# Layer-2 attention passes: four node-sum additions a chunk move from VectorE to TensorE and ScalarE

## The edit

In the layer-2 passes the last four of the eight sums of a chunk (those of half `2 * d + 1`) are no longer added by VectorE. TensorE accumulates a third product onto the two of the pair, identity times the node tile `acc`, so that PSUM holds the new node sum; ScalarE copies it back over the node tile. The accumulation of one sum waits until all earlier sums are stored, by either engine. The products of the next sum may be issued ahead of it. The first four sums of a chunk stay with VectorE. The layer-1 pass, which uses the same function with `dot=False`, keeps its order.

```diff
@@ -1194,22 +1194,12 @@
                     fold(2 * f)
                 if chunk(c):
                     links(c)
-                if chunk(d):
-                    tiles = e.node_tiles(nc, dve, 2 * d + 1)
-                    add(8 * d + 4, tiles[0])
                 if chunk(f):
                     multiply(4 * f + 2)
-                if chunk(d):
-                    add(8 * d + 5, tiles[1])
                 if chunk(c):
                     lower(c)
-                if chunk(d):
-                    add(8 * d + 6, tiles[2])
                 if chunk(f):
                     multiply(4 * f + 3)
-                if chunk(d):
-                    add(8 * d + 7, tiles[3])
-                if chunk(f):
                     fold(2 * f + 1)
                 if chunk(c):
                     weigh(2 * c, 0)
@@ -1326,6 +1316,35 @@
                     pe.wait_ge(weighed, 2 * s + n // 2 + 1)
                     e.add_pair(nc, pe, 4 * s + n, sums, stored, summed, first, width)
 
+            held = {}
+
+            def pairs_on_sums(s, numbers):
+                pe.wait_ge(copied, copies * (s + 1))
+                pe.wait_ge(e.hotted, s + 1)
+                if s not in held:
+                    held[s] = e.node_tiles(nc, pe, s)
+                nodes = held[s]
+
+                def products(n):
+                    p = 4 * s + n
+                    pe.wait_ge(weighed, 2 * s + n // 2 + 1)
+                    after(pe, stored, p - len(sums) + 1)
+                    for i in range(2):
+                        nc.tensor.matmul(sums[p % len(sums)][:, 0:width], e.hot[s % 2][:, 2 * n + i, :],
+                                         e.half(s)[:, 2 * n + i, first:first + width], start=(i == 0), stop=False)
+
+                def sums_so_far(n):
+                    p = 4 * s + n
+                    after(pe, stored, p)
+                    nc.tensor.matmul(sums[p % len(sums)][:, 0:width], k.ident[:, :], flat_tile(acc, nodes[n]),
+                                     start=False, stop=True).then_inc(summed, 1)
+
+                for at, n in enumerate(numbers):
+                    products(n)
+                    if at:
+                        sums_so_far(numbers[at - 1])
+                sums_so_far(numbers[-1])
+
             def step_dot(f):
                 c, d = f - 1, f - 2
                 if chunk(c):
@@ -1333,17 +1352,17 @@
                 if chunk(f):
                     expand(4 * f + 1)
                 if chunk(d):
-                    pairs(2 * d + 1, (0, 1))
+                    pairs_on_sums(2 * d + 1, (0, 1))
                 if chunk(c):
                     send(c)
                 if chunk(d):
-                    pairs(2 * d + 1, (2,))
+                    pairs_on_sums(2 * d + 1, (2,))
                 if chunk(f):
                     expand(4 * f + 2)
                 if chunk(c):
                     spread(c)
                 if chunk(d):
-                    pairs(2 * d + 1, (3,))
+                    pairs_on_sums(2 * d + 1, (3,))
                 if chunk(f):
                     expand(4 * f + 3)
                 if chunk(c):
@@ -1416,22 +1435,55 @@
                 shrink(nc.scalar.activation(drop[:, 1:2], drop[:, 0:1], ACT.Exp, scale=-1.0))
                 nc.scalar.activation(shape[:, :], k.ident[0:8, 0:8], ACT.Copy, scale=drop[:, 1:2]).then_inc(shaped, 1)
 
+            held = {}
+
+            def keep(s, numbers):
+                if s not in held:
+                    held[s] = e.node_tiles(nc, act, s)
+                nodes = held[s]
+                for n in numbers:
+                    p = 4 * s + n
+                    act.wait_ge(summed, p + 1)
+                    nc.scalar.activation(flat_tile(acc, nodes[n]), sums[p % len(sums)][:, 0:width], ACT.Copy).then_inc(stored, 1)
+
+            def step_dot(f):
+                c, d = f - 1, f - 2
+                if chunk(c):
+                    pick(c)
+                if chunk(d):
+                    keep(2 * d + 1, (0, 1))
+                if chunk(c):
+                    e.mark_by_act(nc, act, 2 * c, summed)
+                    form(c)
+                if chunk(d):
+                    keep(2 * d + 1, (2,))
+                e.spot(nc, act, 2 * f + 2, expanded)
+                if chunk(d):
+                    keep(2 * d + 1, (3,))
+                if chunk(c):
+                    act.wait_ge(lowered, c + 1)
+                    nc.scalar.activation(raised_t[:, :], raised_t[:, :], ACT.Exp).then_inc(raised, 1)
+                    place(c)
+                if chunk(c):
+                    e.mark_by_act(nc, act, 2 * c + 1, summed)
+                e.spot(nc, act, 2 * f + 3, expanded)
+
             e.spot(nc, act, 0, expanded)
             e.spot(nc, act, 1, expanded)
+            if dot:
+                for f in range(CHUNKS + 2):
+                    step_dot(f)
+                return
             for f in range(CHUNKS + 1):
                 c = f - 1
                 if chunk(c):
                     pick(c)
-                    if dot:
-                        e.mark_by_act(nc, act, 2 * c, summed)
                     form(c)
                 e.spot(nc, act, 2 * f + 2, expanded)
                 if chunk(c):
                     act.wait_ge(lowered, c + 1)
                     nc.scalar.activation(raised_t[:, :], raised_t[:, :], ACT.Exp).then_inc(raised, 1)
                     place(c)
-                    if dot:
-                        e.mark_by_act(nc, act, 2 * c + 1, summed)
                 e.spot(nc, act, 2 * f + 3, expanded)
```

## The computation

```python
for l in range(L):
    xn = _layernorm(h, ln1_g[l], ln1_b[l])
    q = (xn @ wq[l] + bq[l]).reshape(n, H, DH)
    k = (xn @ wk[l] + bk[l]).reshape(n, H, DH)
    v = (xn @ wv[l] + bv[l]).reshape(n, H, DH)
    scores = jnp.einsum('ehd,ehd->eh', q[dst], k[src]) * scale
    m = jax.ops.segment_max(scores, dst, num_segments=n)
    ex = jnp.exp(scores - m[dst])
    z = jax.ops.segment_sum(ex, dst, num_segments=n)
    attn = ex / z[dst]
    agg = jax.ops.segment_sum(attn[:, :, None] * v[src], dst, num_segments=n)
    ...
```

## Baseline

| what | value |
|---|---|
| median of 3 runs | 5209.9 us |
| profiled execution: own time, span in the trace | 5222.9 us, 5221.1 us |
| granted TensorE clock, whole span | 0.822 |
| busy in the span | TensorE 74%, VectorE 66%, ScalarE 36%, GpSimd 58% |
| first layer-2 pass, by its multiplications | about 2515 to 3140 us |
| second layer-2 pass | about 3475 to 4115 us |
| busy in 3700 to 3800 us (second pass) | TensorE 85.46, VectorE 92.55, ScalarE 66.17, GpSimd 71.39 us of 100; granted clock 0.93 |

### One profiled run, no edit

How to read it: one execution, slowest core, us unless ns; L and a number is a source line. 1 busy time by engine, 2 the same in 40 slices (tenths; PEclk the granted TensorE clock), 3 DMA queues, 4 the chain that set the end, 5 groups by cost and what they waited for, 6 DMA issues and landing times. The chain is left out here.

```text
span 5221.1 us, 60063 instructions
## 1 busy us (share of the span) xinstructions
PE 3858.9 (74%) x16731; PEld 2957.0 (57%) x16731; DVE 3452.5 (66%) x6698; ACT 1886.8 (36%) x3980; POOL 3023.2 (58%) x3023
## 2 busy tenths in 40 slices
PE   0666667776498788866788887988888799855553
PEld 0566356665144666653566666866666586544443
DVE  8998845555687666667699996658999743222224
ACT  0000622222386333325466663436666443200001
POOL 2686767776777777740477771127777321077772
PEclk9755866666799787778899998998999899977776
DMA  1243144444201544442677773137777611233334
GB/s 49 45 97 81 25 123 132 133 131 82 60 3 22 141 130 128 134 87 91 190 230 228 223 215 89 42 115 224 225 223 233 165 64 75 108 105 105 105 105 67
DMA packets 281736, 630.51 MB, mean 121 GB/s; under 512 B 71564, under 2 KB 126192, under 8 KB 278256
## 3 DMA queue, kind: packets, MB, share of 16 engines
q0 software_dynamic: 159168, 436.21, 32.2%
q1 hardware_dynamic: 122288, 190.89, 11.4%
HBM read 560.35 MB, written 65.91 MB: 120 GB/s over the span
## 5 line engine op out<-in xcount | busy, mean ns | idle before, releaser
L1020 PE MATMUL edge_sums<-edge_rows,edge_hot 128*128 128x272 f32 (+2 forms) x3712 | 1248.4, 502 | 591.4 <-issue 253.1
L1020 PEld LDWEIGHTS edge_sums<-edge_rows,edge_hot 128*128 128x128 f32 x3712 | 916.7, 255 | 849.6 <-issue 499.5
L953 POOL DMA_INDIRECT edge_rows<-kv_rows,dst_index x928 | 880.1, 948 | 627.2 <-issue 258.9
L1030 DVE TENSOR_TENSOR l_acc<-l_acc,edge_sums 128x272 f32 (+2 forms) x928 | 394.5, 425 | 456.4 <-PE edge_sums L1020 435.0
L953 POOL DMA_INDIRECT edge_rows<-rel_rows,dst_other_index x464 | 439.6, 947 | 234.4 <-issue 137.5
L953 POOL DMA_INDIRECT begun_rows<-xl_rows,dst_index x464 | 444.1, 957 | 186.7 <-issue 132.6
L953 POOL DMA_INDIRECT edge_rows<-rows,src_index x464 | 439.5, 947 | 163.0 <-issue 131.7
L208 POOL DMA_INDIRECT table_src<-src_src_stage_all x333 | 415.2, 1247 | 155.0 <-issue 100.0
L1284 PE MATMUL edge_own_rows<-dst_x,edge_hot_t 128*128 x1856 | 461.7, 393 | 31.9 <-ACT edge_hot_t L984 21.0
L1284 PEld LDWEIGHTS edge_own_rows<-dst_x,edge_hot_t 128*128 128x128 f32 x1856 | 352.9, 195 | 93.5 <-issue 36.5
L1030 DVE TENSOR_TENSOR last_acc<-last_acc,edge_sums 128x256 f32 x232 | 97.8, 421 | 429.6 <-PE edge_sums L1020 429.4
(11 more groups left out here) (454 smaller groups left out, 6924.3 us busy)
## 6 DMA issues: line engine op xcount, KB each, us to landing
edge_where<-local_dst SPq DMA_DIRECT2D x174, 256.0 KB, 3.8
dst_rank_keys<-in_dst SPq DMA_DIRECT2D x85, 312.5 KB, 3.4
rel_rows<-nodes_out SPq DMA_DIRECT2D x25, 1024.0 KB, 3.8
edge_where<-local_src SPq DMA_DIRECT2D x58, 256.0 KB, 3.4
edge_rows<-kv_rows,dst_index POOLq DMA_INDIRECT x928, 3.9
kv_rows<-nodes_out SPq DMA_DIRECT2D x50, 260.0 KB, 2.0
edge_rows<-rows,src_index POOLq DMA_INDIRECT x464, 2.8
begun_rows<-xl_rows,dst_index POOLq DMA_INDIRECT x464, 2.9
```

Source lines behind the costliest of these rows:

```text
L953: pool.indirect_dma_start(out=self.rows[:, h * U + b, 0:self.width], out_offset=None, in_=self.source[:, :], in_offset=bass.IndirectOffset ...
L1020: last = nc.tensor.matmul(sums[p % len(sums)][:, 0:width], self.hot[s % 2][:, 2 * (p % 4) + i, :], self.half(s)[:, 2 * (p % 4) + i, first: ...
L1030: nc.vector.tensor_tensor(into, into, sums[p % len(sums)][:, 0:width], ALU.add).then_inc(stored, 1)
```

## On the chip

New time over old: 1.0300, so slower.

The changed kernel takes 5376.46 us against 5222.88 us for the kernel before (medians of 8 runs each): 153.6 us more, ratio 1.0300 with a 95% interval of 1.0281 to 1.0320. The forecast was 5350 us, slower, with a range of 5280 to 5420 us.

What follows compares the result with a forecast made beforehand. The prediction took a chunk to be bound by TensorE (about 11 us) and then VectorE (9 us) in turn; new products and waits, less VectorE's saving, gave about +2.5 us a chunk, +145 us over 58 chunks: 5350 us, range 5280 to 5420.

Steps and rivals of the forecast that it cites:

- VectorE is busiest but doesn't bound the chunk alone: Layer-2 chunk: the 20.1 us cycle is about 11 us of TensorE, then 9 us of VectorE, each waiting for the other.
- VectorE's saving is mostly used up by the later expansion: Of 1.7 us taken from VectorE, at most 1.3 us were on the path; delay of the next expansion eats that up.
- 0.6 was put down: Term of -0.6 us a chunk in the forecast's sum, the only one with a minus sign.
- Three products ahead of the second expansion, 1.5 us: Three of TensorE's four new products, 0.5 us each, fall ahead of the expansion VectorE waits for: +1.5 us a chunk.
- The second product's wait, 0.7 us: On TensorE, the second new product waits for ScalarE's copy of the first: 0.5 us, 0.7 us with the handover.
- The fourth product and its wait, 0.5 + 0.4 us: Fourth product (0.5 us) and its wait for a copy behind eight mask instructions (0 to 0.9 us) delay the next expansion.
- The sum, +2.5 us a chunk: Per chunk: +1.5 + 0.7 + 0.5 + 0.4 - 0.6 = about +2.5 us; 58 chunks give +145 us.
- The strongest way to the other side, VectorE alone sets the pace, 5135 us: Chunks shrink until gathers limit them, 20.0 against 21.3 us: about 75 us back; faster by over 0.5% had chance 0.08.
- slack: TensorE already having slack in some chunks was to make the +145 us a little less.

## Review

### Why the forecast held, and where its sum was off

**The main cause.** The change lengthens the stretch of TensorE that VectorE waits for. At full clock a chunk of a layer-2 pass grew from 20.10 to 23.35 us. About 1.4 us of the 3.25 us are the new products themselves: with just these added to the kernel before (at 256 instead of 272 columns), and nothing new to wait for, a chunk took 21.52 us and the kernel 5269.87 us. The other 1.9 us are the two waits for ScalarE's copy ahead of the second and the fourth new product: with the products kept and only the waits gone, a chunk took 21.47 us and the kernel 5238.15 us instead of 5376.46. A smaller part is given back because the falls of TensorE's clock cost less than before: with the clock held at full in both kernels the change costs 169 us, so that is about 15 us of the 34 us between 58 x 3.25 = 188 us and the measured 154 us. The other 19 us lie mostly at the ends of the two passes, where an interval grows by only 1.4 to 1.8 us.

**VectorE is busiest but doesn't bound the chunk alone: right.** It was 92% busy, and it lost 1.7 us of work a chunk. With the additions gone from VectorE, the copies on ScalarE and no new product on TensorE, the kernel took 5188.82 us, only 28 us or 0.5 us a chunk less than the kernel before beside it (5216.99 us). The idle time said so beforehand: in 300 us, 14 chunks, VectorE waited 23 times for TensorE's expansion.

**VectorE's saving is mostly used up by the later expansion: right.** The stretch from the third expansion to the next sums, which VectorE sets, shrank by 0.48 us (0.6 was put down). The forecast gave no working for the 0.6, so that it came near is in part luck; and in the kernel before this stretch varies, mostly from 7.3 to 8.1 us, where it is 7.0 us after the change.

**Three products ahead of the second expansion, 1.5 us: about right.** They measured 1.33 us, at 256 columns.

**The second product's wait, 0.7 us: too small.** It costs 0.98 us. The idle time in its row is 0.66 us, close to the forecast; the remaining 0.3 us lie in the products themselves: apart they take 0.62 and 0.72 us, and in one row without the wait 1.03 us, so in a row they overlap, and a wait between them ends that. A wait costs more than its idle row.

**The fourth product and its wait, 0.5 + 0.4 us: the wait was mis-sized.** Product and wait measured 1.39 us, 0.43 for the product and 0.96 for the wait. The forecast gave the wait 0 to 0.9 us and took about the middle; in the trace it is there in every chunk, because the third copy stands in ScalarE's line behind eight mask instructions and the forming of the link rows, and these start late, after the first two copies.

**The sum, +2.5 us a chunk: 0.75 us too small at full clock, and close to the measured mean of +2.56 us because what the forecast left out has the other sign.** So the forecast of the time was in part lucky. The terms that were too small are the two waits, 0.98 + 0.96 us for 0.7 + 0.4 us. What was left out are the clock and the ends of the passes: the forecast had the average chunk of 21.3 us and the chunk of 20.1 us before it, and took the difference for slack. Most of it is the clock. In the kernel before, TensorE stood idle for 2.5 to 3.4 us ahead of the first half's sums in most chunks, the granted clock fell from 1.00 to 0.50 (from 2.4 to 1.2 GHz) at 28 of 50 of these gaps, and the 16 instructions there took mostly 5.6 or 6.8 us instead of 4.0. After the change the gap is 2.35 us and the clock falls in about every second chunk. That this is cause and not company was shown by filling the gap with four products whose result is overwritten: the clock stayed at 1.00 through both passes, but for their last chunks, in both kernels, the changed one went from 5376.46 to 5343.73 us with nearly all chunks at 23.3 us, and the kernel before went to 5174.36 us, its mean chunk from 21.12 to 20.16 us. The change then costs 169 us. When a gap lets the clock fall is not shown: at the same gap of 2.35 us it fell in one chunk and not in the next.

"TensorE: Matmul & The Clock Gate" of the Trainium skill (Part 1, the HAM clock gate) says that the array's clock is halved or full by how busy the engine has been of late. By that rule idle time on TensorE is not free even off the critical path, and the two traces with filling agree: more instructions on TensorE, less time. How much idle time it takes is not told by the length of one gap: in the kernel with the copies and no new product the clock fell in 41 of 50 chunks behind gaps of about 1.4 us (granted clock 0.91 to 0.95 over 100 us), while in the one without the wait for the copies it stayed at 1.00 with gaps of up to 1.40 us. That stays open.

**The strongest way to the other side, VectorE alone sets the pace, 5135 us: wrong.** Filling TensorE's gap in the kernel before leaves VectorE's work as it was and adds four products to TensorE, and yet 41 us went, with TensorE's clock at full; and products added to TensorE in the kernel before cost 53 us. So TensorE is part of the pace. The kernel that relieves VectorE and adds nothing to TensorE took 5188.82 us and not 5135 us; part of what is missing there are waits for gathers, 18.5 us in 300 us of VectorE's time against 3.7 us before.

**Order matters more than the amount.** With the same instructions, but the second and third expansion ahead of the third and fourth sum, the changed kernel took 5236.56 us, 140 us less: the third and fourth sum and their new products then run while VectorE works, the wait for the third copy disappears, and the gap that let the clock fall is gone. It is still not faster than the kernel before (ratio 1.0026, 1.0014 to 1.0039).

### What to carry to other kernels

Where two engines alternate on one chain, the busiest one's relief is worth only what its own stretch of the chain shrinks by; ask which instructions stand ahead of the one that the other engine waits for, and put the moved work behind it. A chain through two engines and back (product, copy, next product) costs the copy, two handovers and the lost overlap each time: 0.97 us here for a 0.4 us copy. And when a chunk has several typical durations in one trace, look at the granted clock of each before taking their mean as slack.

### What was not expected of the hardware

- The granted clock fell to 0.50 behind gaps in TensorE's work of 2.5 to 3.4 us (before), of 2.35 us (changed kernel, about every second chunk) and even of 1.4 us (the kernel with the copies and no new product, 41 of 50 chunks). It stayed at 1.00 in the passes where the gap was filled, and in the kernel without the wait for the copies, whose gap is at most 1.40 us. A fall costs 1.1 us or 2.7 us of a chunk.
- A dependent product costs 0.3 us more than the idle time that its row shows, since it no longer overlaps the product ahead of it (1.94 us against 0.96 us for the same two products).
- Filling an idle engine with useless products made the kernel before 0.8% faster (5174.36 against 5215.17 us).
